# Sixty of 64 experts taken in order of their load, finer row limits, and an accumulator that starts from the residual

## The edit

Only the first four steps are fixed; steps 4 to 63 go by row count, with 14 limits from 128 down to 72 rows in steps of 4 (8 rows of both tiles together). The eight weight loads of steps 4 to 11 move behind the order. TensorE's order products and VectorE's `ranks` and `order` come one pair sooner. The branch without crowding stands first in each `If`, and the closing work moves into the branches. `acc_a` is not zeroed: ScalarE's queue stores the residual rows `X1` into it, and GpSimd's first scatter waits for that. The end sums `acc_a` and `acc_b` on VectorE alone, adds the last two pairs' products into this sum, and stores the last quarter in two parts. SyncE issues all loads of the accumulators.

```diff
-LEVELS = ((4, 128), (4, 120), (8, 112), (12, 104), (12, 96), (8, 88), (4, 80))
-HALF = [P] * AHEAD + [h for n, h in LEVELS for _ in range(n)]
+FIXED = UN
+LEVELS = ((1, 128), (2, 124), (2, 120), (1, 116), (1, 112), (9, 108), (8, 104), (8, 100), (8, 96), (6, 92), (2, 88),
+          (8, 84), (3, 80), (1, 72))
+HALF = [P] * FIXED + [h for n, h in LEVELS for _ in range(n)]
...
 # SyncE
-                if s == 2 * LF:
-                    for j in range(UN, UN + 3):
-                        weights(j, j)
...
+            sp.wait_ge(order_ready, 1)
+            for j in range(UN, UN + 2):
+                weights(expert(j), j)
             sp.wait_ge(routed, 1)
             for j in range(UN):
                 expert_rows(j, j, 0, 2)
+            weights(expert(UN + 2), UN + 2)
...
+            weights(expert(AHEAD - 1), AHEAD - 1)
...
+            for j in (0, 2):
+                sp.wait_ge(y_stored[j], 16 * 2 * EX // UN)
+            for q in range(4):
+                sp.dma_start(held(XA, q), quarter(acc_a, q)).then_inc(a_in[q], 16)
+            for j in (1, 3):
+                sp.wait_ge(y_stored[j], 16 * 2 * EX // UN)
             for q in range(4):
                 sp.dma_start(held(XB, q), quarter(acc_b, q)).then_inc(b_in[q], 16)
...
 # TensorE
             for p in range(3, NPAIR):
+                pair_gate(p)
                 if p == 3:
...
-                if p == 4:
                     pe.wait_ge(rank_ready, 1)
                     pe.matmul(order_ps, expert_col[:, :], at_rank[:, :], start=True, stop=True)
...
-                pair_gate(p)
                 pair_up(p, pair_halves())
...
 # ScalarE
+            def residual_out(q):
+                act.wait_ge(x1_ready, NT)
+                if q < NT // NQ - 1:
+                    act.wait_ge(sh_add, (q + 1) * NQ)
+                act.dma_start(quarter(acc_a, q), held(X1, q)).then_inc(a_ready, 16)
+
+            for q in (3, 0, 1):
+                residual_out(q)
...
                 silus(Step(0))
+                residual_out(2)
...
 # VectorE
+            pair_product(2)
+            ranks()
+            pair_hidden(2)
+            pair_add(1)
+            order()
...
+            def total(q):
+                xa, xb = (v[:, q * NQ:(q + 1) * NQ, :] for v in (XA, XB))
+                dve.wait_ge(a_in[q], 16)
+                dve.wait_ge(b_in[q], 16)
+                dve.tensor_tensor(xa, xa, xb, ALU.add).then_inc(sum_ready[q], 1)
+
+            def tail_add(p):
+                dve.wait_ge(d2_done, p + 1)
+                dve.wait_ge(sum_ready[3], 1)
+                for t in range(2):
+                    b = NL + 2 * p + t
+                    dve.scalar_tensor_tensor(out=XA[:, b, :], in0=PS[:, pair_home(p)[1], t * D:(t + 1) * D],
+                                             scalar=res_shift[:, b:b + 1], in1=XA[:, b, :],
+                                             op0=ALU.add, op1=ALU.add).then_inc(tail_added, 1)
...
+            def closing():
+                dve.wait_ge(d2_done, NPAIR)
+                tail_product(NPAIR)
+                total(0)
+                total(1)
+                tail_product(NPAIR + 1)
+                total(2)
+                total(3)
+                tail_add(NPAIR)
+                tail_add(NPAIR + 1)
+
+            with dve.If(full < 1):
+                experts(2, EX, graded_half)
+                closing()
+            with dve.Else():
...
 # GpSimd
-            pool.wait_ge(a_ready, 16)
+            pool.wait_ge(a_ready, 16 * 4)
             pool.wait_ge(b_ready, 16)
...
-                load_a()
-                close_b(2)
-                add_a2()
-                add_b(1)
-                add_b(2)
```

More of the change, by code:

```diff
@@ L312, in build @@
         y_stored = sem2("y_stored", UN)
-        b_closed = sem("b_closed")
         a_in, b_in = sem2("a_in", 4), sem2("b_in", 4)
-        a2_added = sem("a2_added")
-        a_added, out_stored = sem("a_added"), sem("out_stored")
+        tail_added, out_stored = sem("tail_added"), sem("out_stored")
         sum_ready = sem2("sum_ready", 4)
@@ L494, in step @@
                         weights(j, j)
-                if s == 2 * LF:
-                    for j in range(UN, UN + 3):
-                        weights(j, j)
[L498 to L502, removed]
-            steps(step)
[L507 to L511, removed]
+            steps(step)
+            sp.wait_ge(order_ready, 1)
+            for j in range(UN, UN + 2):
+                weights(expert(j), j)
             sp.wait_ge(routed, 1)
@@ L515, in _ @@
                 expert_rows(j, j, 0, 2)
-            sp.wait_ge(order_ready, 1)
-            full = sp.value_load(crowded[0:1, 0:1], min_val=0, max_val=T)
-            with sp.If(full > 0):
+            weights(expert(UN + 2), UN + 2)
+            for t in range(TPE):
+                sp.wait_ge(tile_zeroed[t], 16 * ZN)
+            sp.wait_ge(b_ready, 16)
+            weights(expert(UN + 3), UN + 3)
+            sp.wait_ge(pt_done, RG * NT)
+            for j in range(UN + 4, UN + 7):
+                weights(expert(j), j)
+            sp.wait_ge(pv_done, RG * NT)
+            weights(expert(AHEAD - 1), AHEAD - 1)
+            full = sp.value_load(crowded[0:1, 0:1], min_val=0, max_val=T)
+            with sp.If(full < 1):
+                for p in range(EX - UN):
+                    sp.wait_ge(et_done, p + 1)
+                    sp.wait_ge(idx_ready, p + 1)
+                    n = p + UN
+                    expert_rows(expert(n), n % UN, 0, 2, HALF[n])
+                    if p + AHEAD < EX:
+                        sp.wait_ge(dn_done, p + 1)
+                        weights(expert(p + AHEAD), p % AHEAD)
+            with sp.Else():
                 with sp.Fori(0, EX // AHEAD - 1) as i:
@@ L547, in _ @@
                     rest(p, EX + p)
[L548 to L557, removed]
+                for j in range(UN):
+                    sp.wait_ge(y_stored[j], 16 * 3 * EX // UN)
             def tokens(v, q):
@@ L561, in tokens @@
                 return v[q * n:(q + 1) * n, :].rearrange("(t p) d -> p t d", p=P)
-            sp.wait_ge(b_closed, 1)
+            for j in (0, 2):
[4 more added lines that the diff above has]
+                sp.wait_ge(y_stored[j], 16 * 2 * EX // UN)
             for q in range(4):
                 sp.dma_start(held(XB, q), quarter(acc_b, q)).then_inc(b_in[q], 16)
-            for q in range(4):
+            for q in range(3):
                 sp.wait_ge(sum_ready[q], 1)
-                sp.dma_start(tokens(out, q), held(X1, q)).then_inc(out_stored, 16)
-            sp.wait_ge(out_stored, 16 * 4)
+                sp.dma_start(tokens(out, q), held(XA, q)).then_inc(out_stored, 16)
+            for p in range(NTP):
+                sp.wait_ge(tail_added, 2 * p + 2)
+                b = NT - NTL + 2 * p
+                sp.dma_start(out[b * P:(b + 2) * P, :].rearrange("(t p) d -> p t d", p=P), XA[:, b:b + 2, :])\
+                  .then_inc(out_stored, 16)
+            sp.wait_ge(out_stored, 16 * (3 + NTP))
         @block.tensor
@@ L916, in _ @@
             pair_down(1)
+            pe.wait_ge(macc_ready, NT)
+            pe.wait_ge(gexp_ready, NT)
+            pe.wait_ge(topi_ready, NT)
+            pe.matmul(cnt_ps, ones[:, :], Macc[:, :], start=True, stop=True).then_inc(cnt_done, 1)
             for p in range(3, NPAIR):
+                pair_gate(p)
                 if p == 3:
[L920 to L923, removed]
-                if p == 4:
                     pe.wait_ge(rank_ready, 1)
@@ L1002, in experts, with closing_pairs @@
                 in_flight(pe, step, half is even_half)
-            with pe.If(full > 0):
+            def closing_pairs():
+                pair_gate(NPAIR)
+                pair_up(NPAIR, pair_halves())
+                pair_gate(NPAIR + 1)
+                pair_down(NPAIR)
+                pair_up(NPAIR + 1, pair_halves())
+                pair_down(NPAIR + 1)
+            with pe.If(full < 1):
+                experts(2, EX, graded_half)
+                closing_pairs()
+            with pe.Else():
                 experts(2, EX, even_half)
                 experts(1, 2 * EX, even_half)
[L1007 to L1016, removed]
+                closing_pairs()
         @block.scalar
@@ L1088, in step @@
                     act.wait_ge(zero_ready, 1)
-                    for acc, done in ((acc_a, a_ready), (acc_b, b_ready)):
-                        act.dma_start(acc.rearrange("(p n) d -> p (n d)", p=P).rearrange("p (n w) -> p n w", w=na),
-                                     zero[:, 0:na].unsqueeze(1).broadcast_to([P, 4, na])).then_inc(done, 16)
+                    act.dma_start(acc_b.rearrange("(p n) d -> p (n d)", p=P).rearrange("p (n w) -> p n w", w=na),
+                                  zero[:, 0:na].unsqueeze(1).broadcast_to([P, 4, na])).then_inc(b_ready, 16)
                 if live(d1):
@@ L1242, in experts, with closing_silus @@
                 silus(Step(0))
+                residual_out(2)
```

(60 more changed lines are left out.)

## What the kernel has to compute

```python
x = x + attention(layernorm(x))          # X1 in the kernel
h = layernorm(x)
scores = softmax(h @ gate_w.T)           # 64 experts
topk_w, topk_idx = top_k(scores, 6)      # weights divided by their sum
g = einsum('ecd,efd->ecf', buf, w_gate)  # buf: the rows of expert e, up to 384
u = einsum('ecd,efd->ecf', buf, w_up)
eo = einsum('ecf,edf->ecd', silu(g) * u, w_down)          # f: 176
y = zeros.at[st].add(eo[se, pos_c] * weight)              # back to the tokens
x = x + h + y + (silu(h @ sh_gate.T) * (h @ sh_up.T)) @ sh_down.T   # f: 352
```

## Where the time went without the edit

| | us |
|---|---|
| median of 3 runs | 556.03 |
| the profiled execution | 554.9 |
| its span in the trace | 553.1 |
| TensorE busy in the span | 521.9 (94%) |
| VectorE busy | 358.9 (65%) |
| GpSimd busy | 348.1 (63%) |
| ScalarE busy | 275.4 (50%) |

### Its profile

The page is one execution under the profiler, slowest core; times in us unless marked ns, Lnnn a source line. Parts: engine busy times, 40 slices in busy tenths (PEclk is TensorE's granted clock), DMA queues, the critical chain, the costliest instruction groups (busy, mean ns, idle before and its releaser), DMA issues. The chain is left out here.

```text
span 553.1 us, 13563 instructions
## 1 busy us (share of the span) xinstructions
PE 521.9 (94%) x4267; PEld 435.0 (79%) x4267; DVE 358.9 (65%) x1111; ACT 275.4 (50%) x835; POOL 348.1 (63%) x356
## 2 busy tenths in 40 slices
PE   8799999999999798989999999999999999999952
PEld 7698998999889686877777778887887878777641
DVE  3976889999999976655555555555555555566325
ACT  3797978999999832013333333333333333334200
POOL 4474354775666578603666666766777677778845
PEclk9898999899999989999999999999999999999986
DMA  8999999962463282224999999999999999965486
GB/s 285 396 372 395 399 396 388 323 239 94 137 235 105 73 268 109 101 88 102 239 238 231 235 238 238 235 258 255 236 262 246 246 252 244 245 105 82 46 252 221
DMA packets 72946, 125.95 MB, mean 228 GB/s; under 512 B 13792, under 2 KB 49440, under 8 KB 69792
## 3 DMA queue, kind: packets, MB, share of 16 engines
q1 hardware_dynamic: 45056, 65.15, 38.3%
q0 software_dynamic: 25664, 54.83, 37.3%
q10 hardware_dynamic: 2144, 5.00, 2.4%
HBM read 62.62 MB, written 60.42 MB: 222 GB/s over the span
## 5 line engine op out<-in xcount | busy, mean ns | idle before, releaser
L1837 POOL DMA_INDIRECT acc_a<-YE,dest x64 | 97.7, 1527 | 64.8 <-ACT YE L1230 44.1
L1823 POOL DMA_INDIRECT expert_rows<-XR,slot x96 | 95.4, 994 | 51.4 <-issue 27.8
L1837 POOL DMA_INDIRECT acc_b<-YE,dest x64 | 97.5, 1523 | 35.3 <-ACT YE L1230 18.1
L1230 ACT ACTIVATE YE<-PS,wsel 128x256 f32<-128x256 f32 (+6 forms) x128 | 53.5, 468 | 97.1 <-PE PS L978 97.1
L1056 ACT ACTIVATE SMX<-SMX,smax 128x112 f32<-128x112 f32 x256 | 75.0, 387 | 2.8 <-DVE smax L1446 2.8
L1631 DVE TENSOR_TENSOR HE<-SL,PS 128x256 f32<-128x256 f32 (+6 forms) x64 | 24.2, 378 | 74.2 <-ACT SL L1217 73.6
L1622 DVE COPY XET<-PS 128x512 f32<-128x512 f32 (+6 forms) x64 | 38.6, 604 | 24.8 <-PE PS L946 24.6
L1217 ACT ACTIVATE SL<-PS 128x256 f32<-128x256 f32 (+6 forms) x64 | 22.3, 348 | 56.9 <-PE PS L959 56.9
L959 PE MATMUL PS<-XET,W 128*128 128x256 f32 (+4 forms) x192 | 41.2, 358 | 0.0
L959 PEld LDWEIGHTS PS<-XET,W 128*128 128x128 f32 x192 | 32.3, 189 | 9.0 <-issue 7.7
L1432 DVE SCALAR_TENSOR_TENSOR SMX<-PS,mask 128x448 f32<-128x448 f32 x64 | 35.4, 616 | 3.5 <-PE PS L630 3.4
(11 more groups left out here) (232 smaller groups left out, 1110.7 us busy)
## 6 DMA issues: line engine op xcount, KB each, us to landing
expert_rows<-zero POOLq DMA_DIRECT2D x24, 1088.0 KB, 14.0
W<-in_w SPq DMA_DIRECT2D x24, 368.0 KB, 3.6
XB<-in_w SPq DMA_DIRECT2D x15, 368.0 KB, 3.6
SMX<-in_w SPq DMA_DIRECT2D x15, 368.0 KB
XG<-expert_rows SPq DMA_DIRECT2D x20, 272.0 KB, 3.7
XG<-expert_rows SPq DMA_DIRECT2D x20, 238.0 KB, 4.1
XG<-expert_rows SPq DMA_DIRECT2D x20, 204.0 KB, 3.8
W<-in_w SPq DMA_DIRECT2D x24, 128.0 KB, 3.5
```

Of the source, the lines that this page charges most:

```text
L1230: act.mul(YE[0:h, e.slot, t, :], PS[0:h, 5 + t, e.odd * D:(e.odd + 1) * D], wsel[0:h, e.slot, t:t + 1]).then_inc(y_ready, 1)
L1823: pool.indirect_dma_start(rows, bass.IndirectOffsetOnAxis(ap=slot[:, d2 % UN, k:k + 1], axis=0), XR[:, d2 % UN, :], None, bounds_check=EX ...
L1837: pool.indirect_dma_start(target, bass.IndirectOffsetOnAxis(ap=dest[0:h, e.slot, t:t + 1], axis=0), YE[0:h, e.slot, t, :], None, bounds_ch ...
```

## Timing with the edit

Slower: a run takes 1.7% more time than it did.

The changed kernel takes 566.49 us, the median of 10 runs (563.42 to 572.22), against 556.49 us for the kernel before, also the median of 10. The ratio is 1.0173, with a 95% interval of 1.013 to 1.0215: it is slower by some 10 us. Ratios and their intervals compare fast executions alone, so they can differ from the quotient of the medians that stand beside them. The profiled execution took 567.12 us, its span is 565.3 us.

What follows compares the result with a forecast made beforehand. The prediction took TensorE's work per expert to bound the expert stage. Savings of 8.6 + 1.0 less losses of 0.5 and 0.7 gave 8.4 us saved, so 547.6 us, between 543.5 and 551.5.

Steps and rivals of the forecast that it cites:

- Fewer rows are worth 0.021 us each, whatever the number (8.6 us): Expert stage: limits summing to 6,440 instead of 6,848 cut 408 rows, at 0.021 us each 8.6 us saved.
- TensorE's rows set the pitch of the scatters: Expert stage: GpSimd's scatters wait 1.0 to 1.3 us per expert for TensorE, so their pitch follows the row limit.
- At most 0.5 us lost at the handover: Into the expert stage: later weight loads still have until about 265 us, residual stores until 257.2; at most 0.5 us lost.
- 1 us saved by the fall-through: Into the expert stage: TensorE idled 1.64 us behind the branch before its next product; falling through may save 1 us.
- The end 0.7 us longer: Kernel end: last pair's product stands behind two sums needing both accumulators, 1 us later; smaller last stores return part; 0.7 added.
- a crowded handover: Weights and residual stores crowd row loads, end chain waits for later loads: over 8.5 us, about 558 us; slower given 0.05.

## Afterwards

### Why the prediction was wrong

The forecast was 547.6 us, 8.4 us faster; measured were 566.5 us, 10 us slower. **The main cause is three of the new row limits, 124, 116 and 92.** With these nine steps raised to 128, 120 and 96 rows and nothing else changed, the kernel took 557.6 us, a ratio of 0.9997 to the kernel before where the change had 1.0173: 9.8 us (8.9 by the medians). That the other limits brought nothing either has a second cause: the transfers did not keep up with the faster TensorE.

- *Fewer rows are worth 0.021 us each, whatever the number (8.6 us).* This is the step that failed first. A limit also is the number of partitions of GpSimd's scatter. At 124, 116 and 92 rows one scatter took 1.9 to 2.2 us, at the other limits 1.4 to 1.6, and each of these 18 scatters came with about 300 more packets under 512 B (19,680 in all, against 14,273 with the nine limits raised). VectorE's waits for landed scatters between 335 and 530 us were 18 us in the kernel before, 90 after the change and 65 with the nine limits raised. In the kernel before, eight steps raised from 88 to 92 rows cost 8 us (564.9 us, ratio 1.0146), and raised to 96 rows nothing (556.8 us, 0.9984). The slow numbers are 4 times a prime: 31, 29, 23. By the Trainium skill (DMA: Bandwidth & Descriptors, "Why a DMA increments its semaphore by 16 and not by 1") a transfer is split over the largest number of DMA engines up to 16 that divides the slowest dimension of both its sides; the page names an exception for some direct copies. Worked out from that rule, an estimate, it is 4 engines for these three and 10 to 16 for all other limits used. The measured times fall into the same two groups; which engine carried a packet no run here shows, and that part is argued.
- *TensorE's rows set the pitch of the scatters.* TensorE's own steps, one expert each, did follow the rows. In the kernel before its down products came every 4.72 us at 128 rows, 4.34 at 112, 4.14 at 104 and 3.95 at 96, 0.024 us per row, and nothing held them. But the scatters, from which I had read 0.021, started 3.2 us after the down product in step 0 and 7.7 us after it in step 62: at 104 rows the DMA engines were wholly busy at 248 GB/s, and the scatters slipped. There was little room left, and the sum had no term for it. With the nine limits raised TensorE again took 4.2 us a step at 108 rows, but the scatters came only every 4.6 us, at the same 248 GB/s, until from step 26 on they were some 10 us behind. VectorE's choice of a step, which waits for the scatter four steps back, then held TensorE in many of the steps up to 53, by 7.8 us in all (an estimate: its pitch there against its pitch at the same limits where nothing held it). In the changed kernel the slow scatters had used up this room by step 11, where they were 10.6 us behind. The bytes hardly shrink with the limit: 125.95 MB before, 125.51 after. The weights do not depend on it, and the row loads are rounded up to 16 rows, so that 108, 104 and 100 all load 112: the changed kernel issues 26 loads of 238 KB, one for each step of 112 to 100 rows. With half of the gate and up weights left out from step 12 on, the finer limits did bring the gain: ratio 0.975 to the kernel before, against 0.996 for the kernel before with the same half left out, 11.9 us apart (9.7 by the medians), and VectorE no longer waited for scatters. So it was there on TensorE, hidden behind transfers.
- *At most 0.5 us lost at the handover.* TensorE waited there for no weights; what I missed is that the row load of step 4 stands behind all eight weight loads in SyncE's program. It was issued at 261.7 us and TensorE stood 5.8 us for it, 7.5 us more in that step. From 262 to 268 us, in and behind that wait, the granted clock was 0.56 of full speed, most of the time the lower of its two levels, and the four turns of these rows took 1.12 us where those of the step before took 0.60. In two other traces with the same order of issue the step was 1.8 and 4.6 us longer. With the row loads put ahead of the last four weight loads this wait was gone from the trace, but TensorE then stood for the rows of two later steps, and steps 1 to 6 took 26.9 us against 26.1. The time fell only from 557.6 to 555.5 us, with overlapping intervals. What the stall costs in the median stays open.
- *1 us saved by the fall-through.* Not separated by any run: the first scatter of the changed code starts anywhere between 254.6 and 261.1 us.
- *The end 0.7 us longer.* In the two profiled executions it was shorter: from the first scatter of the last step to the end of the span 25.5 us after, 27.9 before. But other traces with the same code at the end have 26.5 to 28.6 us, and 26.9 to 27.1 with the old one, so no difference is shown. The chain was the one I named, the last pair's product behind two sums that wait for `acc_b`: VectorE stood 14.6 us for it before the first sum.

The way to the other side that I named, a crowded handover, was real but not what decided.

### What to carry to other kernels

A size that is also a partition count of an indirect transfer is not free to choose: time the transfer at each candidate. The counts at which a scatter took 1.4 to 1.6 us here are multiples of 16 or have a divisor from 10 to 15; 92, 116 and 124 have none from 5 to 16. Before pricing less work on one engine, look whether the engines and transfers behind it keep up: here the distance from TensorE's product to GpSimd's scatter, step by step, showed the slip in a kernel in which TensorE was not yet held. Ask also whether the bytes shrink along with the work. A load that moves behind a decision also moves everything that stands behind it in the issuing engine's program.

### What the runs showed of the hardware

- A scatter with addition of 1 KB rows took GpSimd 1.43 us at 96 rows and 1.92 us at 92, 2.11 at 116 and 2.23 at 124, against 1.49 at 112 and 1.55 at 128; the kernel with 92 rows in eight steps moved 3,840 more packets under 512 B than the kernel before, 240 per scatter.
- With scatters and weight loads mixed and the DMA engines wholly busy, the expert stage moved about 248 GB/s in both kernels (239 to 254 in stretches of 20 us of the kernel before from 310 to 470 us), while other stretches of the same run moved 399 GB/s.
